# Shorter attention windows, proved from each row's computed sum

**Profiler page.** One profiled execution on the slowest core, in us unless ns is written; L12 is line 12 of the kernel. 1 busy time (PEld: TensorE's weight loads), 2 busy tenths in 40 slices (PEclk: granted clock), 3 DMA queues, 4 the chain that ended last, 5 costly groups with the idle time before them and its releaser, 6 DMA issues. The chain is left out here.

```text
span 1676.0 us, 39911 instructions
## 1 busy us (share of the span) xinstructions
PE 1545.5 (92%) x15352; PEld 678.9 (41%) x15352; DVE 1025.4 (61%) x2709; ACT 1369.7 (82%) x1734; POOL 495.6 (30%) x477
## 2 busy tenths in 40 slices
PE   5998997899989999999999999999999999998986
PEld 3555554223323343333444433334443343322365
DVE  7787875988854454445644544454445444577696
ACT  4787776888988889988889888998889889898821
POOL 1332331000013333333433333334333334122143
PEclk9999998999999999999999999999999999999999
DMA  6758776333343455544445554455554545377795
GB/s 201 261 194 261 246 214 190 88 113 90 90 134 111 131 159 144 140 130 127 136 124 137 152 135 130 131 135 146 133 134 131 133 131 137 103 233 222 218 321 189
DMA packets 197871, 265.28 MB, mean 158 GB/s; under 512 B 87968, under 2 KB 155088, under 8 KB 197424
## 3 DMA queue, kind: packets, MB, share of 16 engines
q1 hardware_dynamic: 165040, 171.44, 37.0%
q0 software_dynamic: 24192, 82.86, 16.3%
q10 hardware_dynamic: 8448, 8.39, 1.4%
HBM read 180.27 MB, written 90.46 MB: 162 GB/s over the span
## 5 line engine op out<-in xcount | busy, mean ns | idle before, releaser
L1457 ACT ACTIVATE probs_att<-SC_att 128x1024 f32<-128x1024 f32 (+10 forms) x1346 | 1126.5, 933 | 135.1 <-PE SC_att L1340 129.9
L1366 PE MATMUL O_att<-probs_att,V_att 128*32 128x512 f32 (+7 forms) x8160 | 666.5, 420 | 40.9 <-DVE probs_att L1484 21.2
L1484 DVE TENSOR_TENSOR probs_att<-probs_att,decay 128x128 f32<-128x128 f32 x1024 | 265.9, 286 | 270.9 <-ACT probs_att L1457 266.7
L1297 POOL DMA_INDIRECT ys<-ys_att,back_of_att x144 | 146.6, 1018 | 465.4 <-DVE ys_att L1548 349.2
L1366 PEld LDWEIGHTS O_att<-probs_att,V_att 128*32 128x32 f32 x8160 | 178.7, 109 | 212.6 <-issue 132.5
L1340 PE MATMUL SC_att<-Q,K_turned_att 64*128 64x512 f16 (+7 forms) x1268 | 223.3, 313 | 11.9 <-issue 5.4
L1340 PE MATMUL SC_att<-Q,K 64*128 64x512 f16 (+9 forms) x1181 | 204.6, 303 | 8.1 <-DVE K_turned_att L1471 7.9
L1340 PEld LDWEIGHTS SC_att<-Q,K_turned_att 64*128 64x128 f16 x1268 | 67.1, 94 | 253.4 <-ACT probs_att L1457 190.7
L1291 POOL DMA_INDIRECT x<-xn,row_of_att x144 | 138.9, 964 | 93.2 <-ACT probs_att L1457 72.6
L1285 POOL DMA_INDIRECT x<-w_rows,owner x72 | 73.5, 1022 | 276.7 <-DVE row_of_att L1531 217.9
L696 POOL TENSOR_TENSOR inverse<-qk_tok,inverse 128x512 f16<-128x512 f32 x64 | 75.3, 1184 | 175.9 <-ACT inverse L728 168.5
(11 more groups left out here) (201 smaller groups left out, 1660.3 us busy)
## 6 DMA issues: line engine op xcount, KB each, us to landing
K<-k_stack SPq DMA_DIRECT2D x86, 256.0 KB
Q<-q_stack SPq DMA_DIRECT2D x86, 256.0 KB
x<-ys POOLq DMA_DIRECT2D x32, 512.0 KB, 5.0
x<-in_x SPq DMA_DIRECT2D x24, 512.0 KB, 6.3
k_stack<-inverse SPq DMA_DIRECT2D x96, 128.0 KB
q_stack<-inverse SPq DMA_DIRECT2D x96, 128.0 KB
inverse<-k_stack SPq DMA_DIRECT2D x42, 256.0 KB
inverse<-q_stack SPq DMA_DIRECT2D x42, 256.0 KB
```

Of the source, the lines that this page charges most:

```text
L1297: nc.gpsimd.indirect_dma_start(keep["ys"], index(back_of[:, t, i:i + 1]), ys[:, i % 2, t, :], None).then_inc(ys_out[i % 2], 16)
L1366: mm = pe.matmul(O[VW * g:VW * (g + 1), col:col + width * len(mine)], V[par][:, k, :], spans[:, j0:j0 + BPB * (len(mine) - 1) + 1:BPB, :], ...
L1457: nc.scalar.activation(probs[home][:, side + chunk.base:side + chunk.base + chunk.width], SC[:, c % SLOTS, start:start + chunk.width], ACT ...
L1484: v.tensor_tensor(diag, diag, decay[:, head_of(chunk.head), :], ALU.mult).then_inc(faded, 1)
```

**Old kernel.**

| What | Value |
|---|---|
| Time, median of 3 (lowest to highest) | 1680.82 us (1677.79 to 1681.09) |
| The profiled execution: its own time, span | 1680.3 us, 1676.0 us |
| Busy: PE, ACT, DVE, POOL | 1545.5, 1369.7, 1025.4, 495.6 us |
| Exponentials, L1457 | 1346, 1126.5 us |
| Value matmuls, L1366 | 8160, 666.5 us |
| Score matmul of 64x512 f16 on K_turned and Q, L1340 | 385 ns each (two halves of the rows side by side) |
| On the chain that ended last, in the last stage | PE L1867 3% of the span; DVE L1010 to L1019 (the inversion) and L1901 to L1908 |

**Task.**

```python
def attn(x, W_qkv, b_qkv, W_out, b_out):        # 16 heads of 16
    slopes = jnp.power(2.0, 8.0 * jnp.arange(0, -H, -1, dtype=jnp.float32) / H)
    qkv = x @ W_qkv.T + b_qkv
    qkv = qkv.reshape(B, S, 3, H, Hd).transpose(2, 0, 3, 1, 4)
    q, k, v = (qkv[0], qkv[1], qkv[2])
    scores = jnp.einsum('bhqd,bhkd->bhqk', q, k) / math.sqrt(Hd)
    rel = jnp.abs(pos[None, :] - pos[:, None]).astype(jnp.float32)
    bias = -slopes[:, None, None] * rel
    probs = jax.nn.softmax(scores + bias[None], axis=-1)
    out = jnp.einsum('bhqk,bhkd->bhqd', probs, v)
    return out.transpose(0, 2, 1, 3).reshape(B, S, D) @ W_out.T + b_out

# x is (4, 2048, 256) float32
xn = _layernorm(x, axis=-1)
s = attn(xn, ...)
# 8 experts of 256 -> 128 -> 256, two per token out of one of two groups, plus one shared expert:
#   y_e = (silu(xn @ w_gate[e]) * (xn @ w_up[e])) @ w_down[e]
g = _silu(ffn(xn, ...))
x = x + s * g
```

**Modification.** NEAR and FAR are the reaches of the limited heads (FAR applies in batch 0 alone, to two query tiles and two key tiles). The new lists limit 12 heads in place of 11 and most reaches are shorter. The proof now takes, for each pair of query tile and key tile, the limit plus the smallest value in the query tile of the logarithm of the row's computed sum (from the float's bits) less the row's shift. It runs per batch on 128 partitions, directly behind that batch's inversion of the sums; for the last batch that is in the last stage. The old proof ran once, on 16 partitions, for all batches. The way down of a feed-forward tile stands at least four chunks behind its gate in place of six, and tiles start every 11,300 columns in place of 12,050. Some small tiles share storage or moved so that the new ones fit.

```diff
-ROUTE_FROM, SIDE_FROM = 8, 8
+ROUTE_FROM, SIDE_FROM, NORMS_AT = 8, 8, 5
 PREFIX_TURNS, LIST_TURN, LISTED_AFTER, TILES_AFTER = (31, 36), 61, 136, 16
-FF_APART = (("turn", 2), ("gate", 3), ("down", 6))
-FF_EACH = 12050
+FF_APART = (("turn", 2), ("gate", 3), ("down", 4))
+FF_EACH = 11300
...
+LOG_OF_BITS, LOG_OF_ONE = np.log(2.0) * 2.0 ** -23, 127 * np.log(2.0)
+SPARE = 0.125
 SLOPE_AT, POS_AT = 2.0 ** 15, 2.0 ** 5
 SHIFT_AT_Q, SHIFT_AT_K = 2.0 ** 8, 2.0 ** 12
 HALF = 64
-NEAR = (64, 64, 128, 128, 192, 256, 320, 448, 640, 896, 1216)
-FAR = (64, 192, 256, 256, 320, 384, 512, 704, 896, 1472, 1792)
+NEAR = (64, 64, 64, 128, 128, 192, 320, 384, 512, 768, 1088, 1408)
+FAR = (64, 192, 256, 256, 256, 320, 448, 576, 896, 1216, 1600, 1792)
...
+    limit = limit.reshape(H, 2, KT // 2, 2, KT).transpose(0, 2, 1, 3, 4).reshape(P, 2, 2, KT)
...
+def load_shifts(engine, keep, b, sem):
+    rows = keep["q_stack"].rearrange("(n r) s -> n r s", r=HALF)[b * H:(b + 1) * H, 0, :]
+    engine.dma_start(keep["shift_in"][:], rows.rearrange("h (e c) -> h e c", c=D)).then_inc(sem, 16)
+
+
+def prove(dve, v, keep, b):
+
+    log, room, low, square, within = (keep[n] for n in ("recip", "room", "low", "square", "within"))
+    at = Steps(dve, keep["proved"], 9)
+    at.begin(b)
+    per_pair = low[:].unsqueeze(2).broadcast_to([P, 2, KT])
+    at(v.tensor_copy(log[:], keep["sums_in"][:].bitcast(I32)))
+    yield
+    at(v.tensor_scalar(log[:], log[:], float(SCORE * LOG_OF_BITS), -float(SCORE * (LOG_OF_ONE + SPARE)), ALU.mult, ALU.add))
+    yield
+    at(v.scalar_tensor_tensor(out=log[:], in0=keep["shift_in"][:], scalar=-SCORE / SHIFT_AT_Q, in1=log[:], op0=ALU.mult, op1=ALU.add))
+    yield
+    at(v.tensor_reduce(low[:], log[:].rearrange("p (t n) -> p t n", t=2), AX.X, ALU.min))
+    yield
+    at(v.tensor_tensor(room, keep["limit"][:, min(b, 1)], per_pair, ALU.add))
+    yield
+    at(v.tensor_tensor(square, room, room, ALU.mult))
+    yield
+    v.tensor_scalar(room, room, 0.0, None, ALU.is_ge)
+    at(v.tensor_tensor(square, keep["norms"][:, b], square, ALU.is_le))
+    yield
+    at(v.tensor_tensor(within[:], within[:], room, ALU.min))
+    yield
+    at(v.tensor_tensor(within[:], within[:], square, ALU.min))
+    at.end()
+
+
 def store_constant(engine, a, keep, b, n, sem):
     rows = slice(b * H, (b + 1) * H)
     q_stack = keep["q_stack"].rearrange("(n r) s -> n r s", r=HALF)
...
                         sp.wait_ge(inverted, 6 * b)
+                        sp.wait_ge(proved, 9 * b)
                     sp.dma_start(sums[:], keep["sums"][(b + 1) * H:(b + 2) * H, :].rearrange("h (e c) -> (h e) c", c=D)).then_inc(sums_in, 16)
+                    load_shifts(sp, keep, b, sums_in)
...
                 def load_pair():
                     sp.wait_ge(peaks_out, 16)
                     sp.wait_ge(routed, 1)
-                    for n in range(3):
-                        sp.dma_start(pair[:, n].rearrange("p b t -> p (b t)"), keep["stats"][n * VW:n * VW + H, :]).then_inc(peaks_in, 16)
+                    for b in range(B):
+                        sp.dma_start(q_peaks[:, b], keep["stats"][0:H, b * KT:(b + 1) * KT].rearrange("h (e t) -> h e t", t=2)).then_inc(peaks_in, 16)
+                    sp.dma_start(keep["limit"][:], a["limit"]).then_inc(peaks_in, 16)
+                    sp.dma_start(k_peaks.rearrange("p b k -> p (b k)"),
+                                 keep["stats"][VW:VW + H, :].unsqueeze(1).broadcast_to([H, P // H, B * KT])).then_inc(peaks_in, 16)
...
                 def reciprocals(b):
-                    dve.wait_ge(sums_in, 16 * (b + 1))
+                    dve.wait_ge(sums_in, 32 * (b + 1))
                     if b > 0:
                         dve.wait_ge(recip_out, 48 * b)
                     else:
                         dve.wait_ge(extreme, 1)
                     yield from invert(dve, v, keep, b)
+                    yield
+                    yield from prove(dve, v, keep, b)
 
...
-                def guard():
-                    wide = [H, B, KT, KT]
-                    of_query = lambda n: pair[:, n].unsqueeze(3).broadcast_to(wide)
-                    of_key = lambda n: pair[:, n].unsqueeze(2).broadcast_to(wide)
-                    dve.wait_ge(peaks_in, 48)
-                    first, rest = slice(0, 1), slice(1, B)
-                    v.tensor_tensor(room[:, first], limit[:, 0:1], of_query(2)[:, first], ALU.subtract)
-                    steps(v.tensor_tensor(room[:, rest], limit[:, 1:2].broadcast_to([H, B - 1, KT, KT]), of_query(2)[:, rest], ALU.subtract))
-                    yield
-                    steps(v.tensor_tensor(product, of_query(0), of_key(1), ALU.mult))
-                    yield
-                    steps(v.tensor_scalar(product, product, 1.05, None, ALU.mult))
-                    yield
-                    steps(v.tensor_tensor(square, room, room, ALU.mult))
-                    yield
-                    steps(v.tensor_tensor(product, product, square, ALU.is_le))
-                    yield
-                    steps(v.tensor_scalar(room, room, 0.0, None, ALU.is_ge))
-                    yield
-                    steps(v.tensor_tensor(product, product, room, ALU.mult))
-                    yield
-                    steps(v.tensor_reduce(within[:], product.rearrange("p b i k -> p (b i k)"), AX.X, ALU.min))
-                    steps.end()
+                def norms():
+                    wide = [P, B, 2, KT]
+                    dve.wait_ge(peaks_in, 16 * (B + 2))
+                    v.tensor_tensor(keep["norms"][:], q_peaks.unsqueeze(3).broadcast_to(wide), k_peaks.unsqueeze(2).broadcast_to(wide),
+                                    ALU.mult).then_inc(norms_ready, 1)
+                    dve.wait_ge(norms_ready, 1)
+                    v.tensor_scalar(keep["norms"][:], keep["norms"][:], 1.05, None, ALU.mult).then_inc(norms_ready, 1)
+                    dve.wait_ge(norms_ready, 2)
...
-                        if b > 0 and h == SIDE_FROM and i % 2 == 0:
+                        if b == 1 and h == NORMS_AT and i == 0:
+                            norms()
+                        if b > 0 and h >= SIDE_FROM and i % 2 == 0:
                             next(inverting[b - 1], None)
-                        if b == 1 and h > SIDE_FROM and i % 4 == 0:
-                            next(guarding, None)
                         for tile in ff_due("take", c):
...
-    AHEAD, ROWS_OUT, INVERT_AT, CHECK_AT = 2 * BPB, 4, 4, 8
+    AHEAD, ROWS_OUT, INVERT_AT, PROVE_AT, CHECK_AT = 2 * BPB, 4, 4, 8, 12
...
                 sp.dma_start(sums[:], keep["sums"][B * H:(B + 1) * H, :].rearrange("h (e c) -> (h e) c", c=D)).then_inc(sums_in, 16)
+                load_shifts(sp, keep, B - 1, sums_in)
...
                         pe.wait_ge(checked, 1)
-                        pe.matmul(G[0:1, D:D + 1], fine[:], ones[:], start=True, stop=False)
-                        pe.matmul(G[0:1, D:D + 1], within[:], ones[0:H, :], start=False, stop=True).then_inc(counted, 1)
+                        pe.matmul(G[0:1, D:D + 1], fine[:], ones[:], start=True, stop=True).then_inc(counted, 1)
...
                 def check():
-                    at = Steps(dve, check_step, 3)
+                    at = Steps(dve, check_step, 4)
                     at.begin(0)
                     at(v.tensor_scalar(most[:], most[:], MOST_RECIP, None, ALU.is_le))
                     at(v.tensor_scalar(least[:], least[:], LEAST_RECIP, None, ALU.is_ge))
                     at(v.tensor_tensor(least[:], least[:], most[:], ALU.mult))
-                    v.tensor_reduce(fine[:], least[:], AX.X, ALU.min).then_inc(checked, 1)
+                    v.tensor_reduce(fine[:], least[:], AX.X, ALU.min)
+                    at(v.tensor_reduce(all_within[:], within[:].rearrange("p t k -> p (t k)"), AX.X, ALU.min))
+                    v.tensor_tensor(fine[:], fine[:], all_within[:], ALU.mult).then_inc(checked, 1)
                     at.end()
 
...
-                inverting = invert(dve, v, keep, B - 1)
+                inverting, proving = invert(dve, v, keep, B - 1), prove(dve, v, keep, B - 1)
                 for j in range(NBLK):
                     if j + 1 < NBLK:
                         scale(j + 1)
                     finish(j)
                     if j == INVERT_AT:
-                        dve.wait_ge(sums_in, 16)
+                        dve.wait_ge(sums_in, 32)
                     if j >= INVERT_AT:
                         next(inverting, None)
+                    if PROVE_AT <= j < PROVE_AT + 3:
+                        for _ in range(3):
+                            next(proving, None)
                     if j == CHECK_AT - 1:
                         check()
                 dve.wait_ge(counted, 1)
-                v.tensor_scalar(keep["redo"][0:1, :], G[0:1, D:D + 1], P + H - 0.5, None, ALU.is_lt)
+                v.tensor_scalar(keep["redo"][0:1, :], G[0:1, D:D + 1], P - 0.5, None, ALU.is_lt)
 
 
...
+            keep |= {
```

(45 more changed lines are left out.)

**Predicted.** The prediction took ScalarE's exponentials and TensorE to share the pace of attention. From 1680.8 us it took 60 off for the windows and added 2 for the proof, 1622.8, given as 1623 us, range 1611 to 1639.

**After the run.** The edit saved 1.2% of the run time.

The changed kernel took 1660.4 us (median of 4, 1659.86 to 1661.86), the kernel before 1679.3 us (median of 4); the ratio is 0.9879, 95% interval 0.9856 to 0.9902. It is faster by about 19 us, where 58 were forecast and the range ended at 1639.

The account below looks back on a forecast made before the run.

Parts of the forecast that it names:

- 60 us off attention for shorter windows: Attention: 65 us less on ScalarE, 61 on TensorE, a few us given back for feed-forward tiles in fewer columns; 60 taken.
- 2 us for the proof in the last stage: Last stage: the fourth batch's proof steps on VectorE, between TensorE's projections, put 2 us on the path.
- as both engines shrink alike, little of it turns into a new wait: Attention: ScalarE loses 65 us and TensorE 61, so little of the saving should become a new wait.
- the 65 forecast: ScalarE in attention: 65,500 fewer columns at 0.90 ns and fewer chunks at 0.13 us each, 59 + 6 us less.
- were to lose 61 us: TensorE in attention: score and value matmuls at 0.95 us per 1024 columns, 61 us less.
- a few us: Attention: the 72 feed-forward tiles keep their work in fewer columns, giving a few us of the saving back.
- said to cost little, from one tile: Way down in attention: two chunks earlier costs little; hidden values ready at 909.5, matmul then at about 909.7.
- an unlikely rival: Way down: stalls of 0.9 us at each of 72 give 65 us back, 1688 us; slower in all 0.03.
- three wide and six small steps: Last stage: the fourth batch's nine proof steps on VectorE, against half a microsecond of slack per block, cost 2 us.
- the stretch of seven exponentials without a gap: Attention, where no feed-forward tile comes between: seven 1024-column exponentials run in 6.66 us.
- the 3400 us of the rival: Proof: one tile pair missing the new bound runs the general path behind the fast one, 3400 us or more; slower in all 0.03.

**Why the prediction missed: the right direction, three sizes wrong.**

The forecast was 1623 us: 60 us off attention for shorter windows, less 2 us for the proof in the last stage, and nothing for the earlier way down. Measured were 1660.4 us, against 1679.3 before. The main cause: attention fell by 21.5 us (1301.5 to 1280.0 in the profiled executions) instead of 60. The shorter windows gave 31 us there and not 60, since the exponentials' saving did not all shorten the pipeline in which they alternate with TensorE, and a new wait of TensorE for the feed-forward tiles' hidden values took 12 us of it back. The last stage grew by 10.8 us instead of 2.

- **The columns were counted right; their price in elapsed time was not, and the step "as both engines shrink alike, little of it turns into a new wait" failed.** The durations of all exponentials, added up (count times mean), fell by 65.6 us (1256.3 to 1190.7), almost exactly the 65 forecast. But neighbours overlap: seven of 1024 columns ran in 6.66 us, 0.95 us each where the row shows 1051 ns. Fewer of them now follow one another so closely (875 in place of 942), the overlap fell by 14 us, and the time in which ScalarE is busy with them fell by 51 us. The row before had the hint: 804 times 1051 ns is 845 us, and its busy time is 769.5. TensorE did not shrink alike: its score and value matmuls together were to lose 61 us and lost 43 (1011.9 to 968.9 us busy). The idle time before the exponentials, nearly all of it waiting for scores, grew by 24 us. With only the windows and their pace put back, attention took 1311.2 us against 1280.0: the windows are worth 31 us.
- **Columns were removed where the exponentials do not set the pace.** 3,712 of the 16,384 columns a batch come from heads 2 and 4, whose windows per key tile went from 384 and 512 columns to 256 and 384. Without the feed-forward tiles, in batches 1 to 3, head 2's exponentials fell by 4.6 us and its time by 0.4 us, head 4's by 4.3 and 0.9. That is some 8 us of the 60, 10 with batch 0, where each of the two took 10.6 us before and after. The trace before already had the hint: batch 0's head 2 took 10.6 us for 6.6 us of exponentials. What limits these heads is not shown. A cost per matmul which falls little with its columns (a 64-column value matmul took 224 ns, a 128-column one 279 ns) is part of it at most: in one batch's head 2 without tiles TensorE's busy time fell from 6.22 to 5.46 us and the head's time only from 6.80 to 6.70.
- **The tiles' fixed work in fewer columns was given "a few us"; it took 15.** Without tiles the new windows shorten attention by 46.3 us, with them by 31.2; each of the two kernels without tiles ran once. The new wait at the way down is not the main part of it: with the gap of six chunks on both sides the windows gave 33.6 us. The 72 tiles need TensorE as long as before, and the columns between them, in which it gets ahead of ScalarE, are what was removed. This last reason is argued; the runs show only that the loss comes and goes with the tiles and the work that belongs to them.
- **The way down two chunks earlier was said to cost little, from one tile; it cost 12 us.** With the six-chunk gap put back alone, attention took 1267.9 us against 1280.0, and the kernel 1651.0 us. In the one tile that I read, the hidden values, ready at 909.5 us, would have been in time for a matmul two chunks earlier, at about 909.7, by 0.2 us. Over all 72, TensorE's weight loads stood waiting for them 30 times, 24.1 us in sum and up to 3.4 us at once; before it was 0.6 us. Scores wait behind such a stall: without it the idle time before the exponentials was 148.4 us and not 159.5. The prediction named this stall, but as an unlikely rival (0.03 for slower), at 0.9 us for each of the 72 tiles, 65 us in all.
- **The proof's steps in the last stage were priced by their width; they were waiting for GpSimd.** A 128x32 step took 0.18 us in attention and 2.11 us in the last stage, where it started 0.3 us behind GpSimd's 2.34 us addition and ended with it, at 1621.18 us against 1621.12. The prediction had set three wide and six small steps against half a microsecond of slack in a block, 2 us in all. There were four such blocks: three of the proof, and the check, which had moved out of an inversion block into one of its own. With the steps placed between VectorE's two operations of a block the last stage took 93.6 us in place of 102.1, with the same work. The trace before had said so: the step at L1013 took 0.42 us in attention and 2.57 us in the last stage, and the inversion's blocks were 6.4 us long where others took 4.18. The Trainium skill states the rule in "SBUF — State Buffer", section "SBUF: two separate sides": the port pair that VectorE and GpSimd share is an exclusive lock, and whichever starts first holds it for the whole instruction: a GpSimd operation, or a VectorE operation in a two-port mode or (against a GpSimd operation that reads SBUF) with two SBUF inputs. The trace agrees: the step, which has two SBUF inputs, ended just behind GpSimd's addition, and VectorE's additions with one input in PSUM took 1.22 us beside it as without it.
- **The proof inside attention was right.** Without its steps attention took 1280.3 us, with them 1280.0.

The parts add up to the 15.9 us by which the spans differ: from the kernel before, the windows and what they do to the tiles give 31 us of attention (34 with the six-chunk gap: 1301.5 to 1267.9), the earlier way down takes 10 to 12 back, the last stage takes 10.8, and 5 us come from attention's earlier begin, which scatters by 7 us among the experiments and is not put down to the change.

Two readings of the prediction were off without moving its sum. By its own rows TensorE spends 0.93 us on 1024 columns, not 0.95, so 59 us and not 61. And the stretch of seven exponentials without a gap does hold a feed-forward tile's matmuls, at 911.33 us. No run shows the 3400 us of the rival in which the proof fails; the proof held.

What stays open: what limits heads 2 and 4, and why the windows' saving in head 4 turned into a loss of 4.6 us with the tiles there. The inversion's steps on VectorE also fall into that head, which takes 9.3 to 9.6 us without tiles where head 3, with as many columns, takes 6.7; this wasn't tried apart. Nor was the tiles' pace, which changed together with the windows.

**What to carry to other kernels.**

When work is taken out of a pipeline of two engines, price it part by part: only where the engine's busy time is close to the elapsed time does its busy saving shorten the kernel, and anything of fixed size that shares the pipeline gets denser. A gap in a schedule is judged by its worst case over all its uses, not by one of them, above all on the engine that the others wait for. Busy time is read from the busy column: count times mean duration prices operations that overlap too high. And a small operation's price is that of the place it is put in: look in the profile for the same kind of operation in the same stage.

**What the runs showed of the hardware.**

- VectorE's small SBUF steps with two inputs lasted until GpSimd's 128x1024 addition ended: 2.11 us for a 128x32 step behind its start, 0.19 us for the same step once GpSimd had ended. A 128x256 step with one f32 input did the same (2.33 us against 0.29). A 128x256 reduction did not: it took 0.41 us with 0.25 us of it beside the addition. The inversion's steps show the wait in every run: 0.42 us for a 128x256 step in attention, 2.57 us in the last stage.
- Neighbouring exponentials on ScalarE overlap: 1051 ns each in the mean for 1024 columns, and seven in a row in 6.66 us.
- In the last stage the granted TensorE clock averaged 0.94 before and 0.89 after, and 0.90 with the steps between; in the kernel after, 16 projection matmuls took 5.87 us at 1562.4 us and 5.41 at 1610.2 where 3.65 is usual, and from 1562.4 to 1565.0 us the granted clock was 0.50, the 1.2 GHz level. With the clock at 0.90 the stage took 93.6 us, so the clock explains little more of the growth than the 2.3 us that are left over the 91.3 of before.
- Without the feed-forward tiles, heads 12 to 15, which visit all 2048 queries, took 28.9 us in each batch from the second on, with a spread under 0.1 us; with them 32.5 to 34.4 us after the change. In these heads the unevenness comes with the tiles.
